# Second feed-forward's LayerNorm, transposes and maximum moved into attention's rounds, with a re-ordered attention lead-in

### What does this kernel compute?

```
def ffn(x):                                   # after attention too, same weights
    xn = (x - mean(x)) * rsqrt(var(x) + 1e-3) * gamma + beta
    g  = max(abs(xn))                         # over ALL sequences, tokens and channels
    xq = clip(xn * 128 / g, -128 + 1e-5, 128 - 1e-5)
    return (xq @ w_q) * (g * mean(abs(weight)) / 128)
def attention(x):                             # 16 heads, causal
    q1, q2, k1, k2 = projections of x (q also of the token before)   # 4 numbers each per head
    Lq, Lk = exterior(q1, q2), exterior(k1, k2)  # 6 numbers, divided by their length
    return softmax(mask(Lq @ (J Lk)^T * 6**-0.5)) @ v @ W_o + b_o
x = x + conv_attention(layernorm(x));  x = x + ffn(layernorm(x))
x = x + attention(layernorm(x));       x = x + ffn(layernorm(x))
x = x + toeplitz_fft(layernorm(x)); ...       # mix, scan, mix
```

### What does the change do?

The second feed-forward gets a LayerNorm of its own (`ffn1_...`) with single buffers. In rounds 2 to 7 of the attention it handles sequence b-2; sequences 6 and 7 follow behind the rounds. Its tiles are normalised by VectorE instead of ScalarE. The kernel spectra move behind the attention's last product. In the lead-in, the length guess of sequence 1 and the normalising of sequence 2 leave the stretch before the rounds for round 0, the first loads are spread over SyncE, GpSimd and ScalarE, the bias product comes after the first transposes, and the transposes and projections of rounds 0 and 1 come 7 and 3 units later.

```diff
+        def ffn1_stats(e, b):
+            if b > 0:
+                e.wait_ge(s("ffn1_rstd"), b)
+            e.wait_ge(s("x_updated"), B * upd["ffn1"] + b + 1 - B)
...
+            e.tensor_scalar(arg_f[:, :], mv_f[:, :, 1], fac, add, ALU.mult, ALU.add).then_inc(s("ffn1_var"), 1)
+        def ffn1_rstd(e, b):
+            if b > 0:
+                e.wait_ge(s("ffn1_z"), b)
+            e.wait_ge(s("ffn1_var"), b + 1)
+            e.tensor_tensor(rstd_f[:, :], arg_f[:, :], minus_half[:, 0:NT], ALU.pow).then_inc(s("ffn1_rstd"), 1)
+        def ffn1_norm(e, b):
+            if b > 0:
+                e.wait_ge(s("ffn1_turned"), b)
+            e.wait_ge(s("ffn1_rstd"), b + 1)
+            for i in range(NT):
+                ins = e.tensor_scalar(z_f[:, i, :], x_tile[:, tile(b, i)], mv_f[:, i, 0:1], rstd_f[:, i:i + 1], ALU.subtract, ALU.mult)
+            ins.then_inc(s("ffn1_z"), 1)
+        def ffn1_turn(e, b):
+            e.wait_ge(s("ffn1_z"), b + 1)
+            if b + 4 < B:
+                e.wait_ge(s("coord_copied"), 2 * (b + 4) + 2)
+            else:
+                e.wait_ge(s("k_split"), B)
+                if b > 0:
+                    e.wait_ge(s("ffn1_xn"), b)
+            for i in range(NT):
+                ins = e.transpose(bank(5)[:, P * i:P * i + P], z_f[:, i, :], ident[:, :])
+            ins.then_inc(s("ffn1_turned"), 1)
+        def ffn1_xn(e, b):
+            e.wait_ge(s("ffn1_turned"), b + 1)
+            e.activation(xnT[:, tok(b)], bank(5), ACT.Identity, bias=gam_beta[:, 1:2], scale=gam_beta[:, 0:1]).then_inc(s("ffn1_xn"), 1)
+        def ffn1_amax(e, b):
+            e.wait_ge(s("ffn1_xn"), b + 1)
+            e.tensor_reduce(amax[:, b:b + 1], xnT[:, tok(b)], AX.X, ALU.max, apply_absolute_value=True)
@@ GpSimd, attention
                     lengths(0, 0)
-                    ln_rstd(e, stage, 2, 0)
+                    load_qk(e, 0, 0, "loaded_by_pool", (1,))
+                    load_qk(e, 0, 1, "loaded_by_pool", (1,))
...
                             add_bias(b + 2, q)
+                        if b >= 2:
+                            ffn1_rstd(e, b - 2)
                         if inside(b + 3):
                             ln_rstd(e, stage, b + 3, 1 - q)
@@ TensorE, second feed-forward, and inside attention's body
-                        for b in range(B):
-                            turn_z(e, stage, b, b % 2)
-                            if b >= B - 4 and b < B - 1:
-                                kernel_spectrum(b - B + 4)
+                        for v in range(3):
+                            kernel_spectrum(v)
+                        ffn1_turn(e, B - 1)
...
+                        later = (7, 3)[b] if b < 2 else 0
+                            if inside(b + 1):
+                                if u == later:
+                                    turn_side(b + 1, 0)
...
+                            if u == 13 and b >= 2:
+                                ffn1_turn(e, b - 2)
+                            if u == 14:
+                                weigh(b, q, 3, 0)
@@ ScalarE, attention
-                    load_qk(e, 0, 0, (1,))
                     copy_z(1, 1)
-                    load_qk(e, 0, 1, (1,))
-                    ln_norm(e, stage, 2, 0)
-                    guess_len(1, 1)
+                    load_qk(e, 0, 1, "loaded", (0,))
...
+                            if b == 0 and u == 3:
+                                guess_len(1, 1)
+                            if b == 0 and u == 4:
+                                ln_norm(e, stage, 2, 0)
...
+                            if u == 14 and b >= 2:
+                                ffn1_xn(e, b - 2)
@@ VectorE, second feed-forward, and attention's body
+                        kernel_copy(0)
+                        ffn1_norm(e, B - 1)
+                        kernel_copy(1)
+                        ffn1_amax(e, B - 1)
...
                             norm_att(b - 1, 1)
+                        if b >= 2:
+                            ffn1_stats(e, b - 2)
...
                             lines_a(b + 2)
+                        if b >= 2:
+                            ffn1_norm(e, b - 2)
...
                             lines_b(b + 2)
-                        if b > 0:
+                        if b > 1:
                             add_att(b - 1)
-                        copy_pv(b, 0)
+                            copy_pv(b, 0)
                         if inside(b + 1):
                             copy_v(b + 1, 1 - q)
+                        if b >= 2:
+                            ffn1_amax(e, b - 2)
                         if inside(b + 2):
                             unit_rows(b + 2)
@@ VectorE, behind the rounds
                     norm_att(B - 1, 0)
-                    lead(e, stage, ln_stats)
+                    ffn1_stats(e, B - 2)
                     copy_pv(B - 1, 1)
+                    ffn1_norm(e, B - 2)
                     norm_att(B - 1, 1)
-                    ln_stats(e, "ffn1", 2, 0)
+                    ffn1_amax(e, B - 2)
                     add_att(B - 1)
+                    ffn1_stats(e, B - 1)
```

More of the change, by code:

```diff
@@ L202, in program @@
         zeroed = slice(zeroed, cursor[0])
-        assert max(feed_forward_end, ratio_end) <= zeroed.start
+        assert ratio_end <= zeroed.start
+        xnT = part([B * T])
+        clipped = [part([T]) for q in range(2)]
+        z_f = part([NT, C])
+        st_f = part([NT, 6])
+        mv_f = part([NT, 2])
+        arg_f = part([NT])
+        rstd_f = part([NT])
         w_qk = sb("w_qk", [P, 2, C])
@@ L319, in program @@
         ln_stages = STAGES[1:]
-        turn_stages = [x for x in ln_stages if x != "toep"]
+        chain = [x for x in ln_stages if x != "ffn1"]
+        link = {x: n for n, x in enumerate(chain)}
+        turn_stages = [x for x in chain if x != "toep"]
         upd = {x: n for n, x in enumerate(ln_stages)}
@@ L376, in ln_norm @@
         def ln_norm(e, stage, b, q):
-            n = B * upd[stage] + b
-            reader, sequence = (ln_stages[upd[stage] - 1], B - 2 + b) if early(b) else (stage, b - 2)
+            n = B * link[stage] + b
+            reader, sequence = (chain[link[stage] - 1], B - 2 + b) if early(b) else (stage, b - 2)
             if not early(n):
@@ L422, in stage_gate, with loads, load_qk @@
                 e.wait_ge(s("x_updated"), B * upd[stage])
[L424 to L432, removed]
+        def loads(b):
+            return 16 * QK_LOADS // 2 * (b + 1)
+        def load_qk(e, b, side, signal, halves=(0, 1)):
             for x in range(3):
@@ L440, in load_qk @@
                             e.dma_start(qkT[b % 2][first:first + COMPS, :, T * side:T * side + T],
-                                        parts[HALF_ROWS * half:HALF_ROWS * (half + 1), side, x, :]).then_inc(s("k_loaded" if side == 1 and b > 0 else "q_loaded"), 16)
+                                        parts[HALF_ROWS * half:HALF_ROWS * (half + 1), side, x, :]).then_inc(s(signal), 16)
         @block.sync
@@ L553, in _ @@
                         lead(e, None, ln_rstd)
-                    for b in range(2, B):
-                        ln_rstd(e, stage, b, b % 2)
                     if stage == "ffn0":
+                        for b in range(2, B):
+                            ln_rstd(e, stage, b, b % 2)
                         e.memset(ones_row[:, :], 1.0)
@@ L606, in _ @@
                     pairs(e, body, fixed=True)
-                    lead(e, stage, ln_rstd)
+                    ffn1_rstd(e, B - 2)
+                    ffn1_rstd(e, B - 1)
                 elif stage == "toep":
@@ L815, in turn_side @@
                     e.wait_ge(s("v_copied"), 2 * b)
+                if side == 1 and b >= 4:
+                    e.wait_ge(s("ffn1_xn"), b - 3)
                 for i in range(NT):
@@ L952, in body @@
                     def body(b, q):
[L953 to L1007, removed]
+                        later = (7, 3)[b] if b < 2 else 0
+                        for u in range(UNITS):
+                            scores(b, q, u)
+                            if inside(b + 1):
+                                if u == later:
+                                    turn_side(b + 1, 0)
+                                if u == later + 1:
+                                    turn_side(b + 1, 1)
+                            if b > 0:
+                                if u == 0:
+                                    weigh(b - 1, 1 - q, 4, 0)
+                                if u == 1:
+                                    weigh(b - 1, 1 - q, 4, 1)
+                                if u == 2:
+                                    weigh(b - 1, 1 - q, 5)
+                                if u == 4:
+                                    turn_pv(b - 1, 1)
+                            if inside(b + 2):
+                                if u == later + 3:
+                                    turn_z7(b + 2, q)
+                                if u == later + 4:
```

(56 more changed lines are left out.)

96 lines of the change are left out of this document (51 added, 45 removed).

### What did one profiled run look like?

One profiled execution on the slowest core, in us unless ns is written; L12 is line 12 of the kernel. 1 busy time (PEld: TensorE's weight loads), 2 busy tenths in 40 slices (PEclk: granted clock), 3 DMA queues, 4 the chain that ended last, 5 costly groups with the idle time before them and its releaser, 6 DMA issues.

```text
span 731.2 us, 16686 instructions
## 1 busy us (share of the span) xinstructions
PE 588.9 (81%) x6220; PEld 392.9 (54%) x6220; DVE 524.8 (72%) x1414; ACT 388.9 (53%) x691; POOL 275.9 (38%) x384
## 2 busy tenths in 40 slices
PE   1889974456589999999998567988777999999675
PEld 1677762454245455455444466877554555665454
DVE  7998858666657767766623768998898776676695
ACT  4598857321377877786787732221574222221474
POOL 7255565211335245244210322777445121111243
PEclk9999995565699999999999578999899999999999
DMA  8401123002113023113110000000000000000012
GB/s 324 98 2 32 32 89 116 0 1 65 34 35 67 27 42 67 32 37 67 34 35 2 1 1 0 1 0 0 2 0 1 0 1 0 1 0 1 1 43 73
DMA packets 35990, 24.98 MB, mean 34 GB/s; under 512 B 22298, under 2 KB 33116, under 8 KB 35532
## 3 DMA queue, kind: packets, MB, share of 16 engines
q1 hardware_dynamic: 31236, 19.24, 9.8%
q0 software_dynamic: 4032, 4.16, 2.9%
q10 hardware_dynamic: 648, 0.59, 0.3%
HBM read 10.32 MB, written 2.10 MB: 17 GB/s over the span
## 4 chain that ended last, share of the span: by engine, by line
PE 35%; issue 18%; DVE 17%; ACT 13%; POOL 7%; DVEq 5%; POOLq 4%; DMA 1%; ACTq 0%
ACT z L388 4%; PE ps L874 4%; POOL shared L440 4%; PE ps L1116 4%; PE ps L1111 3%; ACT shared L1182 3%; DVEq L351 2%; DVE shared L1796 2%; POOLq L372 2%; PE ps L1102 2%; PE ps L1103 2%; PE ps L853 2%; PE ps L924 2%; DVE st L350 2%; PE ps L687 2%
## 5 line engine op out<-in xcount | busy, mean ns | idle before, releaser
L1258 ACT ACTIVATE shared<-ps 128x1024 f32<-128x1024 f32 x144 | 144.6, 1024 | 50.7 <-PE ps L853 49.9
L369 POOL TENSOR_TENSOR rstd<-arg,minus_half 128x4 f32<-128x4 f32 (+1 forms) x56 | 64.0, 1143 | 229.9 <-DVE arg L357 149.3
L388 ACT ACTIVATE z<-x_tile,shift,rstd 128x128 f32<-128x128 f32 (+1 forms) x192 | 78.4, 483 | 47.8 <-POOL shift L373 43.4
L874 PE MATMUL ps<-shared 128*32 128x512 f32 (+7 forms) x1024 | 79.2, 417 | 6.8 <-DVE shared L1614 6.6
L440 POOL DMA_DIRECT2D shared<-shared x84 | 48.5, 585 | 52.8 <-PE ps L853 46.8
L853 PE MATMUL ps<-shared 36*64 36x448 bf16 (+7 forms) x1024 | 57.4, 289 | 0.0
L526 POOL TENSOR_TENSOR shared<-shared 128x512 f32<-128x512 f32 x32 | 35.5, 1109 | 42.4 <-ACT shared L1173 42.3
L407 PE MATMUL ps<-ident,z 128*128 128x128 f32 x128 | 27.6, 355 | 26.5 <-ACT z L388 25.3
L350 DVE BATCH_NORM_STATS2 st<-x_tile 128x6 f32<-128x128 f32 (+1 forms) x224 | 48.3, 277 | 0.0
L874 PEld LDWEIGHTS ps<-shared 128*32 128x32 f32 x1024 | 25.5, 109 | 41.7 <-issue 32.2
L1182 ACT ACTIVATE shared<-shared 128x128 f32<-128x128 f32 x128 | 44.3, 495 | 0.0
(11 more groups left out here) (194 smaller groups left out, 1405.6 us busy)
## 6 DMA issues: line engine op xcount, KB each, us to landing
shared<-shared SPq DMA_DIRECT2D x96, 48.0 KB
shared<-shared POOLq DMA_DIRECT2D x84, 48.0 KB, 3.4
shared<-in_x_blocks SPq DMA_DIRECT2D x4, 512.0 KB, 6.7
x_tile<-in_x SPq DMA_DIRECT2D x1, 2048.0 KB, 11.1
shared<-shared SPq DMA_DIRECT2D x16, 128.0 KB, 2.6
shared<-in_zeros SPq DMA_DIRECT2D x2, 1024.0 KB, 6.2
out_x<-x_tile SPq DMA_DIRECT2D x8, 256.0 KB, 2.3
late<-in_dft_f SPq DMA_DIRECT2D x1, 768.0 KB, 4.2
```

The lines of the kernel that those rows point to most:

```text
L369: ins = e.tensor_tensor(rstd[q][:, 0:k, :], arg[q][:, 0:k, :], minus_half[:, 0:k * NT].rearrange("p (k i) -> p k i", k=k), ALU.pow)
L388: ins = e.activation(z[q][:, i, :], x_tile[:, tile(seq(stage, b), i)], ACT.Identity, bias=shift[q][:, i:i + 1], scale=rstd[q][:, 0, i:i + 1])
L874: ins = e.matmul(bank(4)[32 * i:32 * i + 32, KB * j:T], v_pair[q][:, j, 4 * g + i, :], pr_, start=(j == 0), stop=(j == 4))
L1258: e.activation(dst, src, ACT.Exp, scale=SCALE).then_inc(s("p_ready"), 1)
```

### How fast was the old version?

| what | value |
| --- | --- |
| time, median of 3 runs | 729.62 us (725.47 to 732.21) |
| the profiled execution, its span | 733.06 us, 731.2 us |
| granted TensorE clock, mean of the span | 0.915 |
| TensorE, VectorE, ScalarE, GpSimd busy | 588.9, 524.8, 388.9, 275.9 us |
| exponentials L1258: 144 of them | 1.02 us each |
| statistics of one sequence (L350, L353, L357) on VectorE | 0.86 + 0.38 + 0.16 us |
| normalising four tiles on ScalarE (L388), on VectorE (L391, as the scan does it) | 1.64 us, 1.04 us |
| power for the reciprocal root on GpSimd (L369) | 1.0 to 1.2 us |
| xn of one sequence on ScalarE (L1223), its maximum on VectorE (L1656) | 0.78 us, 0.69 us |
| copy of the weighted values that frees their bank (L1614): TensorE's waits for it in L874, whole span | 6.6 us |

### What happened to the run time?

Slower: a run takes 0.66% more time than it did.

The changed kernel takes 731.62 us (median of 14 runs, 727.99 to 737.10) against 727.56 us of the kernel before (14 runs): ratio 1.0066, 95% interval 1.0046 to 1.0087. It is slower by 0.66%, which is 4.8 us, where 717 us was forecast.

The account below looks back on a forecast made before the run. TensorE was taken to set the rounds' pace, 25.4 of 27 us busy. Gains of 12 behind the attention and 8 in the lead-in, less 4 for transposes and 4 for waits, gave 12 us less: 717 us, range 708 to 725.

Parts of the forecast that it names:

- The stretch behind the attention: Last update of x to first clip: only sequence 7's preparation left, 9 to 10 of 21 us, gaining 11 to 12.
- The lead-in: Before round 0: first exponential at about 181 instead of 188.1 us, no waiting for sequence 1 in round 0; 8 us gained.
- The cost in the rounds: Six rounds with second feed-forward work: 4 us for four more transposes each, plus 4 us of new waits.
- The term for new waits: In the rounds, normalising ahead of the bank-freeing copy and power ahead of the shift: 0.5 to 0.8 us each, 4 in all.
- VectorE's new work: In the rounds: 3.2 us more on VectorE, busy 19.3 of 27 us, claimed to fit its idle time.
- The case for the other side: Full rounds wait 4 us each for VectorE and GpSimd, delayed projections eat lead-in's gain: about 740 us; over 1% slower, chance 0.06.

Follow-up runs that it names:

- feed-forward's part alone: Changed kernel with the lead-in and the order of rounds 0 and 1 of the kernel before: 727.65 us (10 runs), ratio 1.0006.
- lead-in part alone: Kernel before with the edits of the lead-in and rounds 0 and 1, second feed-forward's LayerNorm still behind the attention: 731.68 us against 727.18, ratio 1.0069.

### Why was the prediction wrong?

The main cause: the new order of rounds 0 and 1 costs more than the shorter lead-in brings. In it TensorE's transposes and projections come seven and three units later, and with them ScalarE's normalisings (unit 15 instead of 12) and length guesses (unit 17 instead of 14). With the early start and this order, and nothing of the second feed-forward in the rounds, the kernel was slower by 0.69% (0.34 to 1.04); with the same early start and the old order it was faster by 0.31% (0.05 to 0.57). Most of the price is ScalarE's part of the order: with TensorE's work still late and only ScalarE's two normalisings and one guess moved, the kernel was 0.05% slower (-0.27 to 0.38). The second feed-forward's part alone made no difference: ratio 1.0006 (0.9984 to 1.0027). So the whole, slower by 0.66% or 4.8 us, is the lead-in's part. Against the forecast: for the lead-in a gain of 8 us stood there and a loss of 5.0 was measured, for the feed-forward a gain of 4 (12 behind the rounds less 8 in them) and a loss of 0.4.

- **The stretch behind the attention (12 us of gain forecast, 9 to 10 us left) was right.** From the last update of x to the first clip there were 21.0 us before and 9.4 after, from the last exponential 32.1 and 19.3; with the feed-forward's part alone the latter was 21.6. Only the chain of one sequence and the kernel spectra are left.
- **The lead-in (8 us forecast) was near as a stretch and wrong as a gain.** The first exponential came 8.0 us earlier in the profile of the changed kernel, and 5.3 to 6.5 us earlier in those of five other kernels with the same start, counted from the first statistics; that the one profile met the 8 is partly luck. The step that failed is the sentence that the units of round 0 would then no longer wait for sequence 1, with all 8 us counted as gain and the later projections, normalisings and guesses put at nothing. The units do not wait for sequence 1, but sequences 2 and 3 pay. What bounds these rounds is the chain of projection, lines, length guess, lengths and unit rows, through four engines. It was not made shorter and, with the projections and the guess later, ended no earlier: the unit rows of sequence 3 started 134.1 us behind the first statistics after the change and 134.2 before (243.35 - 109.26 and 245.87 - 111.65). So the 3.5 us by which the first exponential of round 2 came earlier, counted so, were lost at once, in the gap of 7.1 us behind it.
- **The holes cost more than their length.** Rounds 1 and 2 took 26.9 and 27.1 us before, 32.0 and 34.2 after, and 32.4 and 32.5 with the lead-in part alone. The granted clock was 1.00 before and 0.92 and 0.90 after: it fell from 2.4 to 1.2 GHz behind the holes of 5.2 us and 4.2 us, and for the same 408 matmuls TensorE was busy 27.6 us in round 1 instead of 25.3. The Trainium skill, page "TensorE: Matmul & The Clock Gate", section "Why this matters for your kernels", warns of idle gaps between bursts of matmuls because the clock falls behind them. By that rule these holes had a price beyond their length, and the trace agrees with 0.92 and 0.90.
- **Which wait ends last was in the trace of before, unread.** GpSimd's shift of the means waited 1.7 to 3.2 us there too in rounds 0 to 4, while VectorE computed lines, and in round 1 ScalarE's normalising at unit 12 came just after it, at 239.67 us against 239.05. In the changed round 0 ScalarE stood 4.88 us for it, in order, with two exponentials and the next length guess behind. With those normalisings put behind the guesses, and one guess two units earlier, the loss of the lead-in part (0.69%) was down to 0.05%: a difference of 0.64%, give or take 0.48. So this order is most of the price of the new order, and how much exactly the runs do not fix.
- **The cost in the rounds (8 us forecast: 4 for transposes, 4 for new waits) was too low.** With only the second feed-forward's part, rounds 2 to 7 were 13.6 us longer. The four transposes' 0.66 us in each was right. The term for new waits (0.5 to 0.8 us a round) left out the clock: with the normalising ahead of the copy of the weighted values TensorE waited 2.34 us for that copy instead of 0.96, and rounds 3 and 4 took 30.2 us at a clock of 0.94 (30.7 and 30.8 us at 0.93 and 0.90 with the feed-forward's part alone). With the normalising behind the copy, and its transposes, xn and maximum later too, they took 27.6 us at 1.00: 0.5 us above before, no more than the 0.66 us of the transposes. In that kernel the stretch behind the rounds gave 4.2 of 8.4 us back, so its time, 1.0049 (1.0024 to 1.0073) of before, cannot be told from that of the change. VectorE's new work was also taken too low: 3.2 us a round were counted, and its busy time rose from 19.3 us in a full round of before to 24.2 in round 3; an operation of 0.17 us that took 2.23 there (shown further down) makes most of the difference.
- **The case for the other side was named, with too little weight.** It had the delayed projections eat the lead-in's gain, and the gain was eaten, though mostly by ScalarE's order; it had the full rounds wait for VectorE as well, and they did. Its 740 us was too high, and not being faster by over 1% had a chance of 0.22.

What stays open: how much of the price of the new order is the clock and how much the waits themselves, since no run held one and changed the other. The profiles do not add up to the launches either. From the first statistics to the first clip they show 0.4 us more for the whole change where the launches have 4.8, 4.1 against 5.0 for the lead-in's part, 1.9 against 0.4 for the feed-forward's, and with the normalising behind the copy 2.0 us less where the launches have 3.6 more. One profile per kernel cannot do better: the launches of the changed kernel alone run from 727.99 us at a mean clock of 0.925 to 737.10 at 0.911. Round 6, 3.0 us longer in the changed kernel at a clock of 0.93 and 1.1 longer with the feed-forward's part alone at 1.00, was not taken apart.

### What carries over to other kernels?

Before counting an earlier start as a gain, find the chain that feeds the rounds behind it and ask when its last link is ready; if that does not move, the start only moves the hole, and moving the feeding work later makes the hole longer. When an in-order engine gets a new place for an operation, look up how long its input waited in the old trace, even where nobody waited for it. Price a new wait of TensorE in a full round, such as the 2.34 us here, by what the granted clock does behind it, and not by its length alone.

### What did the runs show of the hardware that was not expected?

- A VectorE operation can be held as GpSimd's are. The negation of the means, 128x4, took 0.17 us in every round of before. In rounds 2, 3 and 4 of the changed kernel it took 2.30, 2.23 and 2.25 us, in round 2 ending with GpSimd's addition of the bias (259.75 to 261.04 us):

```profile
258.77 2.30 DVE L361 TENSOR_SCALAR minus_mean<-mv 128x4 f32<-128x4 f32 x1
...
261.06 0.68 DVE L1592 COPY shared<-ps 128x512 f32<-128x512 f32 x1
...
287.50 2.23 DVE L361 TENSOR_SCALAR minus_mean<-mv 128x4 f32<-128x4 f32 x1
...
317.68 2.25 DVE L361 TENSOR_SCALAR minus_mean<-mv 128x4 f32<-128x4 f32 x1
```

  In these rounds the statistics had moved back by about one and a half microseconds behind those of the second feed-forward, and so met the addition. All four kernels with the second feed-forward in the rounds show 1.7 to 2.3 us there, and the four without it 0.17 or 0.18. What it costs in the end is not shown: VectorE had 1.2 and 1.3 us idle at that place in round 4 of before, and no run takes the meeting away alone.
- The same wait of 2.34 us was followed at once by full-speed matmuls in round 2 (16 of them in 1.07 us) and by slow ones in round 3 (1.93 us). Whether a wait of that length costs the clock changed from round to round.
